# A down projection by seven block products instead of eight, its partial sums kept in fp32 on chip

## The edit

In the down projection a step now covers 256 rows of the output, 1024 tokens (a half) and 2048 of the sum of 8192: four parts of the sum, eight pairs of row blocks, two halves make 64 steps. Each step is seven products of eight matmuls into three PSUM variables, double buffered. ScalarE (in the first part) or VectorE (in the others) adds them into fp32 accumulators in SBUF. VectorE makes four sums of each weight piece; ScalarE takes the zero point off. VectorE forms four differences of each h block, and seven blocks of operands go to DRAM where four went. They come back in 56 loads of 1 MB. When the fourth part of a pair is done, ScalarE applies silu, VectorE multiplies by s, and VectorE or (odd blocks of the second half) GpSimd adds x. `PARTS` says after which step a block is combined. The scratch of y has another order of axes. The diff, cut to its core:

```diff
+ND = 64
+HBLK = {"T2": 0, "B11": 1, "T1": 2, "T3": 3, "B21": 4, "B22": 5, "T4": 6}
+HSLOT = {"B11": 0, "B22": 1, "B21": 3, "T1": 0, "T3": 2, "T2": 1, "T4": 3}
+NTB = 11
+def dstep(d):
+    return d // 32, (d // 8) % 4, d % 8
+PARTS = {d: [] for d in range(ND + 1)}
+for _i, _qs in enumerate([[0], [1], [2], [3], [4], [5], [6], [7, 8], [9, 10], [11, 12],
+                          [13, 14], [15]]):
+    PARTS[25 + _i] += [(0, _q) for _q in _qs]
+for _i, _qs in enumerate([[0, 1], [2], [3, 4], [5], [6, 7], [8], [9, 10],
+                          [11, 12, 13, 14, 15]]):
+    PARTS[57 + _i] += [(1, _q) for _q in _qs]
...
-    h_scr = nc.dram_tensor("h_scr", [FI, T], BF16, kind="Internal").ap()
+    h_scr = nc.dram_tensor("h_scr", [2, 4, 7, 128, 4096], BF16, kind="Internal").ap()
...
-    y_scr = nc.dram_tensor("y_scr", [4, 128, 16, 512], BF16, kind="Internal").ap()
+    y_scr = nc.dram_tensor("y_scr", [4, 16, 128, 512], BF16, kind="Internal").ap()
...
+    TR = [at(f"TR{r}", (0, 8, 16, 24, 48, 56, 112, 120, 196, 32, 40)[r], 4096, BF16)
+          for r in range(NTB)]
+    wd = [at(f"wd{r}", (128, 176, 160)[r], 4096, F16) for r in range(3)]
+    wz = [at(f"wz{r}", (136, 168)[r], 4096, F16) for r in range(2)]
+    acc = [at(f"acc{r}", 64 + 4 * r if r < 12 else 144 + 4 * (r - 12), 1024, F32)
+           for r in range(16)]
+    sv = [at(f"sv{r}", 184 + 2 * r, 1024, BF16) for r in range(2)]
+    xs = [at(f"xs{r}", 188 + 4 * r, 1024, F32) for r in range(2)]
...
+    DY = [bank(f"DY{r}", (5, 0)[r], 1) for r in range(2)]
+    DX = [bank(f"DX{r}", (7, 1)[r], 1) for r in range(2)]
+    DZ = [bank(f"DZ{r}", (6, 2)[r], 1) for r in range(2)]
...
+        for b in range(9):
+            load_tb(e, b)
         e.wait_ge(S["c_mm"], 64)
+        for b in range(9, 56):
+            if b >= NTB:
+                ph, j = (b - NTB) // 7, (b - NTB) % 7
+                e.wait_ge(S["d_mm"], 7 * (8 * ph + 7) + j + 1)
+            load_tb(e, b)
+    def load_tb(e, b):
+        ph = b // 7
+        e.dma_start(TR[b % NTB][:], h_scr[ph // 4, ph % 4, b % 7]
+                    ).then_inc(S[f"tb_ld{b % NTB}"], 16)
...
-        e.dma_start(y_scr[tt // 4, :, 4 * g + h4:4 * g + h4 + 2,
-                          (tt % 4) * 128:(tt % 4) * 128 + 128],
+        e.dma_start(y_scr[tt // 4, 4 * g + h4:4 * g + h4 + 2, :,
+                          (tt % 4) * 128:(tt % 4) * 128 + 128].rearrange("h p t -> p h t"),
                     ys[p % 2][:].rearrange("p (h t) -> p h t", h=2)
                     ).then_inc(S[f"y_st{p % 2}"], 16)
...
         e.wait_ge(S["y_st0"], 16 * (y_last(jc) // 2 + 1))
         e.wait_ge(S["y_st1"], 16 * (y_last(jc) // 2 + 1))
-        e.dma_start(YC[jc][:], y_scr[jc].rearrange("p h t -> p (h t)")
+        e.dma_start(YC[jc][:].rearrange("p (h t) -> p h t", h=16),
+                    y_scr[jc].rearrange("h p t -> p h t")
...
+    def store_h(e, n, blk):
         k2, mt, half, up = step(n)
+        b, i = 2 * k2 + half, HSLOT[blk]
+        if blk[0] == "B":
+            e.wait_ge(S["hh"], 4 * b + i + 1)
+        else:
+            e.wait_ge(S["h_t"], 4 * b + ("T1", "T3", "T2", "T4").index(blk) + 1)
+        kk = k2 % 8
+        e.dma_start(h_scr[half, k2 // 8, HBLK[blk], :, kk * 512:kk * 512 + 512],
                     hs[4 * half + i][:]).then_inc(S[f"h_st{4 * half + i}"], 16)
...
+        e.wait_ge(S["c_mm"], 48)
+        load_wd(e, 2)
+        for d in range(ND):
+            if 1 <= d and d + 2 < ND:
+                e.wait_ge(S["d_mm"], 7 * d)
+                load_wd(e, d + 2)
+            if d == 24:
+                load_xs(e, 0, 0)
+                load_xs(e, 0, 1)
+            for part in PARTS[d]:
+                pool_part(e, *part)
+        for part in PARTS[ND]:
+            pool_part(e, *part)
         for r in range(4):
+            e.wait_ge(S[f"o_st{r}"], 16 * 8)
+    def pool_part(e, half, q):
+        if on_pool(half, q):
+            add_x(e, half, q)
+        g = 16 * half + q + 2
+        if g < 32:
+            load_xs(e, g // 16, g % 16)
+    def load_wd(e, d):
+        e.dma_start(wd[d % 3][:], dw_d[d % 32]).then_inc(S[f"wd_ld{d % 3}"], 16)
+    def part_done(e, g):
+        e.wait_ge(S[f"e_o{g % 2}"], g // 2 + 1)
+    def load_xs(e, half, q):
+        g = 16 * half + q
+        if g >= 2:
+            part_done(e, g - 2)
+        else:
+            for r in range(4):
+                e.wait_ge(S[f"s_st{r}"], 16 * 16)
+        e.dma_start(xs[g % 2][:], xT_d[q * 128:(q + 1) * 128,
+                                       half * 1024:(half + 1) * 1024]
+                    ).then_inc(S[f"xs_ld{g % 2}"], 16)
+        e.dma_start(sv[g % 2][:], s_scr[q * 128:(q + 1) * 128,
+                                        half * 1024:(half + 1) * 1024]
+                    ).then_inc(S[f"xs_ld{g % 2}"], 16)
+    def on_pool(half, q):
+        return half == 1 and q % 2 == 1
+    def add_x(e, half, q):
+        g = 16 * half + q
+        e.wait_ge(S["e_sg"], g + 1)
+        e.tensor_tensor(acc[q][:], acc[q][:], xs[g % 2][:], OP.add
+                        ).then_inc(S[f"e_o{g % 2}"], 1)
...
+    def h_diffs(e, n):
+        k2, mt, half, up = step(n)
+        b = 2 * k2 + half
+        b11, b22, b12, b21 = (hs[4 * half + i] for i in range(4))
+        e.wait_ge(S["hh"], 4 * b + 4)
+        e.wait_ge(S[f"h_st{4 * half}"], 16 * (2 * k2 + 1))
+        e.tensor_tensor(b11[:], b12[:], b11[:], OP.subtract).then_inc(S["h_t"], 1)
+        e.wait_ge(S["h_t"], 4 * b + 1)
+        e.tensor_tensor(b12[:], b22[:], b12[:], OP.subtract).then_inc(S["h_t"], 1)
+        e.wait_ge(S["h_t"], 4 * b + 2)
+        e.wait_ge(S[f"h_st{4 * half + 1}"], 16 * (2 * k2 + 1))
+        e.tensor_tensor(b22[:], b22[:], b11[:], OP.subtract).then_inc(S["h_t"], 1)
+        e.wait_ge(S["h_t"], 4 * b + 3)
+        e.wait_ge(S[f"h_st{4 * half + 3}"], 16 * (2 * k2 + 1))
+        e.tensor_tensor(b21[:], b21[:], b22[:], OP.subtract).then_inc(S["h_t"], 1)
...
+            if n >= 4 and n % 4 < 2:
+                h_diffs(e, n - 2)
+            if n == NS - 1:
+                h_diffs(e, n - 1)
...
+        for d in range(ND):
+            half, ph, rp = dstep(d)
+            c1, c2 = acc[2 * rp], acc[2 * rp + 1]
+            y, x, z = DY[d % 2], DX[d % 2], DZ[d % 2]
+            if ph:
+                e.wait_ge(S["d_mm"], 7 * d + 1)
+                e.wait_ge(S["d_z2"], d - 7)
+                e.tensor_tensor(c1[:, 512:1024], y[:], c1[:, 512:1024], OP.add
+                                ).then_inc(S["d_y1"], 1)
+            e.wait_ge(S["d_mm"], 7 * d + 2)
+            e.wait_ge(S["d_y1"], d + 1)
+            if ph == 0:
+                e.wait_ge(S["d_x1"], d + 1)
+            e.tensor_tensor(c1[:, 512:1024], x[:], c1[:, 512:1024], OP.add
+                            ).then_inc(S["d_xa"], 1)
+            if ph:
+                e.wait_ge(S["d_y2"], d - 7)
+                e.wait_ge(S["d_y3"], d - 7)
+                e.tensor_tensor(c2[:].rearrange("p (b t) -> p b t", b=2),
+                                x[:, None, :].to_broadcast([128, 2, 512]),
+                                c2[:].rearrange("p (b t) -> p b t", b=2), OP.add
+                                ).then_inc(S["d_x1"], 1)
+            e.wait_ge(S["d_mm"], 7 * d + 3)
+            e.wait_ge(S["d_x1"], d + 1)
+            e.tensor_tensor(c2[:, 512:1024], z[:], c2[:, 512:1024], OP.add
+                            ).then_inc(S["d_z1"], 1)
+            e.wait_ge(S["d_mm"], 7 * d + 4)
+            e.wait_ge(S["d_z1"], d + 1)
+            e.tensor_tensor(c2[:, 512:1024], y[:], c2[:, 512:1024], OP.add
+                            ).then_inc(S["d_y2"], 1)
+            if d + 1 < ND:
+                d_sums(e, d + 1, True)
+            if ph:
+                e.wait_ge(S["d_mm"], 7 * d + 5)
+                e.wait_ge(S["d_x2"], d - 7)
+                e.tensor_tensor(c1[:, 0:512], x[:], c1[:, 0:512], OP.add
+                                ).then_inc(S["d_x2"], 1)
+            if d + 1 < ND:
+                d_sums(e, d + 1, False)
+            e.wait_ge(S["d_mm"], 7 * d + 6)
+            e.wait_ge(S["d_xa"], d + 1)
+            e.tensor_tensor(c1[:, 512:1024], z[:], c1[:, 512:1024], OP.add
+                            ).then_inc(S["d_z2"], 1)
+            e.wait_ge(S["d_mm"], 7 * d + 7)
+            e.wait_ge(S["d_x1"], d + 1)
+            e.tensor_tensor(c2[:, 0:512], y[:], c2[:, 0:512], OP.add
+                            ).then_inc(S["d_y3"], 1)
+            for part in PARTS[d]:
+                combine(e, *part)
+        for part in PARTS[ND]:
+            combine(e, *part)
+    def d_sums(e, d, first):
+        w, z = wd[d % 3], wz[d % 2]
+        a11, a12, a21, a22 = (w[:, i * 1024:i * 1024 + 1024] for i in range(4))
+        z1, z2, z3, z4 = (z[:, i * 1024:i * 1024 + 1024] for i in range(4))
+        e.wait_ge(S["d_sub"], d + 1)
+        if first:
+            if d >= 2:
+                e.wait_ge(S["d_mm"], 7 * (d - 2) + 6)
+            elif d == 1:
+                e.wait_ge(S["c_mm"], 64)
```

(196 more changed lines are left out.)

## The computation

```python
xn = layernorm(x)                      # x: 8 x 2048 tokens x 2048, fp32
Q, K, V = xn @ Wq.T, xn @ Wk.T, xn @ Wv.T   # 16 heads, 4 KV heads, size 128; rope on Q, K
s = (softmax(causal(Q K^T / sqrt(128))) V) @ Wp.T
g = (xn @ Wg.T); u = (xn @ Wu.T)       # Wg, Wu: 8192 x 2048, (int - 128) * scale per row
h = silu(g) * u                        # 2048 tokens x 8192
d = h @ Wd.T                           # Wd: 2048 x 8192, (int - 128) * scale per row
out = x + s * silu(d)
```

## Where the time went without the edit

| what | value |
|---|---|
| time, median of 3 | 3393.05 us |
| profiled execution: its time, its span | 3396.76 us, 3394.9 us |
| spans of the 8 cores | 3372.0 to 3394.9 us, granted clock 0.990 to 0.994 |
| busy: PE, DVE, ACT, POOL | 3285.3, 1794.9, 1001.6, 266.6 us |
| down projection begins | about 2500 us |
| 2520 to 2900 us: PE busy, DVE busy, DMA share | 380.00, 67.64 us, 0.69 |
| 2900 to 2960 us (h of the second half is loaded): DMA share | 0.99, 245 GB/s |
| 2960 to 3360 us: PE busy, DVE busy, DMA share | 400.00, 66.68 us, 0.58 |

### Profiler output for the unedited kernel

The page is one execution under the profiler, slowest core; times in us unless marked ns, Lnnn a source line. Parts: engine busy times, 40 slices in busy tenths (PEclk is TensorE's granted clock), DMA queues, the critical chain, the costliest instruction groups (busy, mean ns, idle before and its releaser), DMA issues.

```text
span 3394.9 us, 49322 instructions; the slowest of 8 cores (3372.0 to 3394.9 us)
## 1 busy us (share of the span) xinstructions
PE 3285.3 (97%) x16064; PEld 1546.3 (46%) x16064; DVE 1794.9 (53%) x2937; ACT 1001.6 (30%) x1667; POOL 266.6 (8%) x300
## 2 busy tenths in 40 slices
PE   5999999999999999999999999969999999999998
PEld 3444444444444444444444444434444444444443
DVE  4588666777667776667785668732112112111221
ACT  4400135455444455344544354520000000000000
POOL 0000011110111011111101110100000000000000
PEclk9999999999999999999999999989999999999999
DMA  8345345556545666445654556588376459955662
GB/s 223 102 89 89 63 79 99 103 113 120 109 89 101 105 126 119 91 89 115 111 110 104 97 104 112 109 158 225 89 193 139 84 127 209 242 120 118 142 137 56
DMA packets 486936, 408.16 MB, mean 120 GB/s; under 512 B 376608, under 2 KB 427808, under 8 KB 467744
## 3 DMA queue, kind: packets, MB, share of 16 engines
q0 software_dynamic: 24192, 155.20, 27.6%
q1 hardware_dynamic: 431008, 213.98, 27.0%
q10 hardware_dynamic: 31488, 35.83, 3.1%
HBM read 409.12 MB, written 79.69 MB: 144 GB/s over the span
## 4 chain that ended last, share of the span: by engine, by line
PE 80%; DMA 7%; DVE 5%; ACT 4%; issue 3%; SPq 0%; ACTq 0%; DVEq 0%; POOL 0%; POOLq 0%
PE d_ps L989 24%; PE Y_ps L923 15%; PE X_ps L923 10%; PE Z_ps L923 10%; PE jb L897 8%; PE c_ps L981 6%; DMA PT<-E 3%; PE sc L941 3%; DVE nm L547 3%; PE o_ps L958 3%; ACT E L767 2%; PE jb L916 2%; DMA wd<-dw 1%; DMA wk<-wk 1%; ACT L767 1%
## 5 line engine op out<-in xcount | busy, mean ns | idle before, releaser
L989 PE MATMUL d_ps<-hT,wd 128*128 128x512 bf16 x4096 | 885.9, 379 | 4.2 <-ACT gg L870 2.7
L989 PEld LDWEIGHTS d_ps<-hT,wd 128*128 128x128 bf16 x4096 | 400.9, 98 | 489.0 <-issue 7.0
L923 PE MATMUL X_ps<-XC,raw 128*128 128x512 f16 x2048 | 485.5, 380 | 6.2 <-DVE qst L514 3.7
L923 PE MATMUL Y_ps<-T,ws 128*128 128x512 f16 x2048 | 484.8, 380 | 2.6 <-DVE rr L627 2.6
L767 ACT ACTIVATE E<-sc,nm 128x1024 bf16<-128x1024 f32 (+7 forms) x384 | 329.9, 862 | 374.3 <-DVE nm L551 184.8
L689 DVE TENSOR_SCALAR wd<-wd 128x4096 bf16<-128x4096 bf16 x64 | 78.0, 1226 | 566.5 <-DMA wd<-dw 566.5
L547 DVE TENSOR_REDUCE nm<-sc 128x1 f32<-128x1024 f32 (+7 forms) x384 | 337.0, 906 | 64.5 <-PE sc L944 33.4
L923 PEld LDWEIGHTS X_ps<-XC,raw 128*128 128x128 f16 x2048 | 195.1, 98 | 226.5 <-issue 9.8
L923 PEld LDWEIGHTS Y_ps<-T,ws 128*128 128x128 f16 x2048 | 194.6, 98 | 223.8 <-issue 6.1
L424 POOL TENSOR_TENSOR qq<-qq,s 128x512 f32<-128x512 f32 x128 | 171.5, 1340 | 1452.4 <-DVE qq L637 1452.4
L870 ACT ACTIVATE gg<-d_ps,ds_c 128x512 f32<-128x512 f32 x64 | 43.9, 687 | 745.4 <-PE d_ps L989 672.4
(11 more groups left out here) (71 smaller groups left out, 2841.5 us busy)
## 6 DMA issues: line engine op xcount, KB each, us to landing
wd<-dw POOLq DMA_DIRECT2D x64, 1024.0 KB, 11.0
raw<-gw POOLq DMA_DIRECT2D x32, 1024.0 KB, 8.9
raw<-uw POOLq DMA_DIRECT2D x32, 1024.0 KB, 8.8
h_scr<-hs SPq DMA_DIRECT2D x256, 128.0 KB, 3.1
hT<-h_scr SPq DMA_DIRECT2D x16, 2048.0 KB, 23.6
xr<-x SPq DMA_DIRECT2D x16, 1024.0 KB, 12.6
xs<-xT SPq DMA_DIRECT2D x32, 512.0 KB, 10.0
out<-oo ACTq DMA_DIRECT2D x64, 256.0 KB, 10.7
```

The costliest lines, as they stand in the source:

```text
L923: i = e.matmul(ps[:], w[:, blk * 1024 + cc * 128:blk * 1024 + cc * 128 + 128], x[:, cc * 512:cc * 512 + 512], start=(first and cc == 0), s ...
L989: return e.matmul(d_ps[b][:], wd[q % 4][:, il * 512 + hl * 128: il * 512 + hl * 128 + 128], hT[:, ic * 1024 + jl * 512:ic * 1024 + jl * 51 ...
```

## Forecast, written ahead of the run

TensorE was taken as the limit of the down projection, if the other engines keep up with 12.1 us steps. Sum: 3393 - 111 + 20 + 26 + 4 - 10 = 3322 us; stated 3318 us, range 3282 to 3362.

## On the chip

Slower: a run takes 1.6% more time than it did.

| | before | after |
|---|---|---|
| median time | 3392.56 us | 3444.76 us |
| ratio after to before, 95% interval | | 1.0158 (1.0135 to 1.0181) |
| granted clock, core 0 | 0.994 | 0.978 |

What follows compares the result with a forecast made beforehand.

Steps and rivals of the forecast that it cites:

- The differences of h: In gate and up: the differences fall in VectorE's lighter gate steps and cost 4 us.
- The products: In the down projection: seven products for eight leave 3584 of 4096 matmuls, 775 us, 111 us less.
- Waits in the down projection: TensorE's waits there as DMA gets tighter, most where blocks are combined: 20 us added.
- the way to a worse time: Weights, h operands, x and stores overload DMA where blocks are combined; such steps stretch 3 to 4 us, ending near 3375 us.
- The tail: After the last product: five blocks combined through two buffers, three rounds and a store, about 50 us, 26 us more.
- The layout of y: At 2235 us, a 30 us transpose during y's 16 KB row loads; rows broken to 1 KB give 10 us back.

## Afterwards

### Why the prediction was wrong

A time of 3318 us was forecast, 2% below 3393 us (the forecast's terms add up to 3322 us); measured were 3444.76 us, where the kernel before took 3392.56 us (ratio 1.0158). The main cause is that four new VectorE instructions for each block of h, 2.06 us together, were put ahead of the row maxima of attention, on which TensorE's next work hangs. The forecast gave them 4 us; gate and up, where they stand, grew by 67 us (1859.7 to 1926.7 us, median of the cores).

- **The differences of h.** They were put at 4 us, since they would fall in steps in which VectorE has less to do. The step that failed is this price by VectorE's load, with no wait of another engine in it. VectorE works in program order, and the four differences stood right ahead of the row maxima of attention, on which the exponentials hang, and on those the buffer for the next scores. TensorE waited 73.1 us for that on core 0, where it had waited 10.9 us; the stage grew by 75 us there, and part of the other 13 us lies in matmuls at a lower clock behind these waits (eight steps, which grew by 3.4 to 4.4 us and not by 1.4 to 2.1 us). With the differences placed after the maxima, and nothing else changed, gate and up took 1861.9 us, and the kernel went from a ratio of 1.0158 to 0.9929 to the kernel before: the added work fits, its place did not. With this one order mended the change is faster by 0.7% (0.4 to 1.0%).
- **The products.** Seven for eight was right: undisturbed steps took 12.09 us, 773.8 us for all 64, where 4096 matmuls at the same pitch take 884.3 us. The gain of 110 us is there.
- **Waits in the down projection, put at 20 us.** The stretch took 64 us more than 64 undisturbed steps (837.5 - 773.8). On core 0, with 74 us more, TensorE's waits were 54.4 us, and the other 19 us fit matmuls at a lower clock (granted clock 0.97, where it had been 1.00): a term for the clock behind waits was not in the forecast. The kind of wait was named as the way to a worse time: weights, operands of h, x, s and stores meet where blocks are combined. The size was wrong: the forecast went by a landing time of the kernel before (11.0 us for a weight piece), not by what it becomes when all these loads meet. At the change of the halves the DMA share was 1.01 with 260 GB/s, and operands of h took 22.7 us to land at the median, the weights up to 31.6 us there. With the operands of h not loaded again 29 us of these waits went; with the weight loads issued first in GpSimd's order most of the wait moved to other loads (837.5 and 835.2 us). With the last product and sum done on 8 of 1024 columns alone 11 us went, half of it within the noise. What the rest is made of stays open. The Trainium skill ("DMA: Bandwidth & Descriptors", Issuing engines are not separate DMA queues) says that transfers that ScalarE, SyncE or GpSimd starts all run on the same 16 engines and interleave; this trace agrees: from 2840 to 3080 us weights took 15.0 us to land at the median and stores of finished blocks 13.3 us, against 11.5 and 7.8 us over the whole span, though GpSimd issues the ones and ScalarE the others.
- **The tail, put at 26 us more.** It was 34 more (11.7 to 45.7 us). The rounds were as described; after the last matmul the chain shows three loads of x and s behind one another:

```profile
3401.45 8.14 DMA sv<-s_scr
3409.68 1.24 DVE acc L850
3410.95 0.10 issue
3411.05 2.34 POOL acc L509
...
3414.49 6.67 DMA sv<-s_scr
...
3426.44 6.45 DMA sv<-s_scr
```

  The error is in the tail before: the chain left TensorE 23.7 us before the end, but only because it turned to the bank that was done first; the matmuls of the other banks went on for 12 us beside silu and sum.
- **The layout of y, put at 10 us gained.** No gain shows: the longest wait for a transpose was 16.7 us before and 15.1 us after (medians of the cores, which lie between 11.0 and 24.5 us), and 17.7 us with the differences moved.

The sum from the trace: +67.0 - 50.9 + 34.0 = +50.1 us, measured +52.2 us. Where the forecast had 4 - 10 us for gate and up, -111 + 20 us for the down projection and 26 us for the tail, the stretches miss it by 73, 40 and 8 us.

### What to carry to other kernels

Price an instruction that is added to an engine's program by what stands behind it in that order, not by the engine's busy share: here VectorE had 30% of its time free (1294.3 of 1856 us busy before, in gate and up) and still held the chain by 2 us, step after step; moved behind the head of the chain, the same work cost some 2 us in the whole stage. Where a change shortens the compute of a stage and also adds transfers, add up what all queues move per step in the tightest stretch; here that share was 1.0, and another order of the loads mostly moved the wait. Take the tail from the last instruction of the busy engine, not from where the chain leaves it.

### What was not expected of the hardware

In one step of gate and up on core 0 TensorE waited 2.01 us, a wait that the change had added, then 0.40 us as it did before, and then ran eight matmuls of 128x512 in 3.36 us instead of 1.89 us. The granted clock was 0.50 there, the lower of its two levels (1.2 and 2.4 GHz), and 1.00 soon after (stretch; its length; busy PE, PEld, DVE, ACT, POOL; granted clock; DMA share; GB/s):

```profile
821.00:828.00 7.00, 5.63 (x28) 2.41 (x25) 5.05 (x9) 3.32 (x5) 0.00 (x0) 1.00 0.37 70
828.00:830.00 2.00, 0.96 (x4) 0.41 (x5) 0.31 (x2) 1.97 (x5) 0.00 (x0) 0.96 0.00 0
830.00:833.00 3.00, 3.00 (x10) 1.17 (x8) 2.87 (x4) 0.00 (x0) 0.00 (x0) 0.50 0.36 50
...
834.00:840.00 6.00, 6.00 (x36) 3.27 (x35) 5.30 (x9) 4.83 (x8) 2.15 (x2) 1.00 0.39 116
```

So a short wait can cost nearly twice its length: this step took 19.9 us, where the same step took 16.1 us before. In the next step a wait of 1.50 us was followed by matmuls at the usual pace. On core 0 eight steps of gate and up grew by 3.4 to 4.4 us, each with such a stretch at the lower level; the others in which the differences held the maxima of rows with over 1024 keys grew by 1.4 to 2.1 us.
